# A dense feed-forward's norm, computed while the gate and up weights are being gathered

### Which function is being tuned?

```python
def _layernorm(x, axis=-1, eps=1e-05):
    m = jnp.mean(x, axis=axis, keepdims=True)
    v = jnp.var(x, axis=axis, keepdims=True)
    return (x - m) / jnp.sqrt(v + eps)
...
def _reorder_quantize_x(x, idx):
    scale = jnp.max(jnp.abs(x)) / GLOBAL_DIV
    xr = (x / scale)[:, idx]
    scale_x = jnp.max(jnp.abs(xr), axis=1, keepdims=True) / FP8_MAX
    return (_fp8(xr / scale_x), scale_x, scale)

def _qlinear(qx, scale_x, scale, W, idx, out_idx=None):
    Wr = W[:, idx]
    w_scale = jnp.max(jnp.abs(Wr), axis=1, keepdims=True) / FP8_MAX
    qw = _fp8(Wr / w_scale)
    y = qx * scale_x @ (qw * w_scale).T * scale
...
g = _qlinear(qx, sx, sc, w_gate, up_reorder_index, out_idx=down_reorder_index)
u = _qlinear(qx, sx, sc, w_up, up_reorder_index, out_idx=down_reorder_index)
t = silu(g) * u      # t is quantised in the same way and multiplied by w_down
```

### What does the change do?

The norm's two parts, the one on ScalarE and the one on VectorE, are called earlier in the programs of their engines. On ScalarE it now stands ahead of the copies of layer 1's turned weights and products; on VectorE it stands behind the masks and counts and ahead of the wait for the gathered weights. `norm.wait_tiles` stays where it was.

```diff
             for h in range(HEADS + 1):
                 if h < HEADS:
                     copy_turned(h)
                 if h >= 1:
                     copy_product(h - 1)
-            norm.scalar(a)
...
+            norm.scalar(a)
             for h in range(HEADS + 1):
...
+            norm.vector(v, chain)
             v.wait_ge(gathered, 16 * 2 * IC)
             v.wait_ge(ld1, 80)
...
             chain.mark(v.tensor_scalar(k.down_scale[:, :], k.down_scale[:, :], k.gates[0:TT, 2:3], None,
                                        ALU.mult))
-            norm.vector(v, chain)
             norm.wait_tiles(v, NT)
```

### What did one profiled run look like?

How to read it: one execution, slowest core, us unless ns; L and a number is a source line. 1 busy time by engine, 2 the same in 40 slices (tenths; PEclk the granted TensorE clock), 3 DMA queues, 4 the chain that set the end, 5 groups by cost and what they waited for, 6 DMA issues and landing times. The chain is left out here.

```text
span 3250.0 us, 88342 instructions
## 1 busy us (share of the span) xinstructions
PE 2869.8 (88%) x34660; PEld 2067.2 (64%) x34660; DVE 2343.4 (72%) x3387; ACT 2126.3 (65%) x2836; POOL 1286.1 (40%) x731
## 2 busy tenths in 40 slices
PE   5899999999999999964549899999999999999839
PEld 3466666666666666643334677777777777777729
DVE  4666666666666666649875788888878888888646
ACT  4577777777777777733334676666666666667626
POOL 2222222222222222225530555555555555555522
PEclk8899999999999999976769999999999999999969
DMA  4333333332333333230014211111111111111054
GB/s 109 72 79 79 79 79 80 78 78 73 77 78 79 80 79 79 70 107 1 0 32 181 77 53 52 51 51 51 51 51 44 51 51 51 51 52 45 1 183 138
DMA packets 138107, 225.50 MB, mean 69 GB/s; under 512 B 22593, under 2 KB 98914, under 8 KB 136421
## 3 DMA queue, kind: packets, MB, share of 16 engines
q1 hardware_dynamic: 134885, 214.10, 23.2%
q0 software_dynamic: 2528, 5.05, 0.5%
q10 hardware_dynamic: 288, 0.69, 0.1%
HBM read 117.78 MB, written 22.27 MB: 43 GB/s over the span
## 5 line engine op out<-in xcount | busy, mean ns | idle before, releaser
L2343 POOL TENSOR_TENSOR probs_lo<-probs,probs_hi 125x896 f16<-125x896 f32 x384 | 734.9, 1914 | 659.1 <-ACT probs_hi L2162 659.1
L2156 ACT ACTIVATE probs<-shifted,mask_bias 125x896 f32<-125x896 f32 x384 | 400.1, 1042 | 404.5 <-DVE shifted L2203 375.7
L1067 DVE TENSOR_REDUCE maxima<-psum 112x1 f32<-112x496 f32 (+1 forms) x1024 | 510.0, 544 | 169.9 <-PE psum L846 166.4
L1174 POOL TENSOR_TENSOR kc<-kc,krs 128x1536 f32<-128x1536 f32 x64 | 220.4, 3444 | 735.3 <-ACT krs L1004 735.3
L2267 DVE CUSTOM_DVE_ANT_0 masked<-psum,bias_row 128x1500 bf16<-128x1500 f32 x224 | 385.3, 1720 | 169.2 <-PE psum L2011 160.8
L2058 PE MATMUL psum<-rows_hi,probs_hi 125*128 125x129 f16 x2688 | 478.3, 221 | 19.4 <-DVE rows_all L2211 8.4
L2062 PE MATMUL psum<-rows_hi,probs_lo 125*128 125x129 f16 x2688 | 477.1, 221 | 0.0
L2060 PE MATMUL psum<-rows_lo,probs_hi 125*128 125x128 f16 x2688 | 476.3, 220 | 0.0
L2203 DVE TENSOR_TENSOR shifted<-psum,shift 125x896 f32<-125x896 f32 x384 | 417.5, 1087 | 47.2 <-PE psum L2043 45.5
L1020 ACT ACTIVATE probs<-psum 124x896 f32<-124x896 f32 x384 | 355.2, 925 | 134.4 <-PE psum L832 134.4
L2162 ACT ACTIVATE probs_hi<-shifted,mask_bias 125x896 f16<-125x896 f32 x384 | 394.3, 1027 | 0.0
(11 more groups left out here) (401 smaller groups left out, 5685.4 us busy)
## 6 DMA issues: line engine op xcount, KB each, us to landing
key_stack<-key_hi SPq DMA_DIRECT2D x512, 96.0 KB
key_stack<-key_lo SPq DMA_DIRECT2D x256, 96.0 KB
rows<-in_ctx_dram SPq DMA_DIRECT2D x32, 750.0 KB
bias_row<-bias_scratch SPq DMA_DIRECT2D x32, 750.0 KB, 4.0
rows_raw<-in_ctx_dram SPq DMA_DIRECT2D x96, 248.0 KB
w<-in_L_ffn_w_dram SPq DMA_DIRECT2D x16, 1024.0 KB, 9.2
q_hi_scratch<-q_stage_hi SPq DMA_DIRECT2D x4, 1792.0 KB, 5.7
q_lo_scratch<-q_stage_lo SPq DMA_DIRECT2D x4, 1792.0 KB, 10.5
```

The lines of the kernel that those rows point to most:

```text
L1067: last = v.tensor_reduce(k.maxima[:, m, c:c + 1], k.bank(maxima_bank(m, b), (0, TT), hi - lo, lo), AX.X, ALU.max)
L2156: a.activation(k.probs[j % 2][0:CH1, :, :].rearrange("p h c -> p (h c)"), src, ACT.Exp, bias=bias, scale=SCALE1 / (UP * UP)).then_inc(p_do ...
L2343: g.tensor_tensor(k.probs_lo[j % 3][:, :], k.probs[j % 2][0:CH1, :, :].rearrange("p h c -> p (h c)"), k.probs_hi[j % 3][:, :], ALU.subtrac ...
```

### How fast was the old version?

| | |
|---|---|
| median of three runs | 3253.91 us (3249.71 to 3256.12) |
| the profiled execution's own time | 3251.75 us |
| its span in the trace | 3250.0 us |
| PE busy | 2869.8 us (88%) |
| DVE busy | 2343.4 us (72%) |
| ACT busy | 2126.3 us (65%) |
| POOL busy | 1286.1 us (40%) |
| DVE busy from 1420 to 1460 us | 17.69 of 40 us |
| DVE busy from 1500 to 1540 us | 35.38 of 40 us |
| ACT busy from 1500 to 1540 us | 4.74 of 40 us |

### What was predicted before the run?

VectorE was taken to set the pace in the dense feed-forward's preparation, about 130 us of 3254 us. Savings of 19.5 - 0.5 - 5 = 14 us gave 3240 us, with 3234 to 3247 for 8 in 10.

### Did it help?

New time over old: 0.9957, so close to no change.

The median of five runs is 3239.83 us (3237.57 to 3240.41), against 3253.53 us (3249.71 to 3256.12) before: a ratio of 0.9957, with a 95% interval of 0.9945 to 0.9969. That is 13.7 us less. The profiled execution took 3240.41 us, with a span of 3238.7 us. Both profiled executions lie inside the spread of their runs, so the two spans (11.3 us apart) are compared less well than the stage itself, the preparation of layer 0's feed-forward (`ffn_prepare`). I measure it from GpSimd's first operation in it (line 1345) to the first matmul of the feed-forward (line 1670).

A forecast was written before the change was run, and what follows sets the result against it.

The forecast's parts named there:

- The saving of 19.5 us: In the feed-forward's preparation, VectorE's norm (1504.79 to 1524.29) leaves its old place, where nothing else towards the quantised input moves.
- The cost in the gap: In VectorE's 14.32 us wait, the norm takes 8.2 us plus 6.4 for 16 tiles, near 14.6, overrunning by about 0.5.
- No blocking by the gathers: In VectorE's wait GpSimd only issues gathers, so none of the old tiles' some 5 us of blocking was expected.
- The masks' new place: Beside the spreading of weight scales, GpSimd's four masks of 2.4 us can each hold up one diagonal operation: 5 us.
- The sum: Over the feed-forward's preparation, 19.5 - 0.5 - 5 = 14 us saved, with later stages simply moving forward.
- The way to a slower kernel: Norm and gathers delay weights, products and quantising some 20 us, masks block spreading 9.6: about 3263 us; slower, chance 0.03.

### Why was the prediction right, and where its terms were off?

The kernel became 13.7 us faster, from 3253.53 to 3239.83 us. The layer norm, which stood for 19.5 us on VectorE's path (1504.79 to 1524.29), now fills a wait of 14.3 us for the gathered and loaded weights. 5.55 us of that were given back: GpSimd multiplies the normalised rows by a mask in four long operations (the masks), these start once the rows are there and GpSimd is free, and they now fall beside the spreading of the weight scales over the partitions and hold VectorE's operations there. 19.5 less 5.55 is 13.95 us on VectorE, and the preparation of the feed-forward, in which all this happens, shrank by 13.76 us. With the norm moved early but behind the wait, so that the gap stayed idle, the kernel took 3254.81 us, against 3252.67 for the kernel before beside it: the gain is the gap.

**The saving of 19.5 us.** The prediction said that all of the norm leaves its place, and it did: the copies of the turned weights now follow directly on the last operation of the spreading. It also said that nothing else on the way to the quantised input moves in these 19.5 us. That was too strong: three of the four masks ran in them (from 1514.48), beside the tiles that they held up. With the statistics alone moved early, 7.2 us of the gain came (3245.49 us), against the 7.33 us that they and ScalarE's two steps took in their old place.

**The cost in the gap.** The prediction put the norm at 14.6 us and the overrun of the gap at 0.5 us. This term was mis-sized: the norm took 13.41 us and overran nothing; 0.97 us of waiting are left, and ScalarE's first weight copy came on time (26.65 us into the preparation, against 26.61). The prediction's own 14.6 less the wait of 14.32 would be 0.3, not 0.5. Sixteen tiles need 5.26 us, not 6.4, since consecutive operations of 408 ns start every 0.32 us.

**No blocking by the gathers.** The prediction expected none, as GpSimd only issues gathers then, and none came: the tiles take between 405 and 412 ns, and the gather issues about 0.95 us as before. The Trainium skill (SBUF — State Buffer, section "SBUF: two separate sides") warns that a VectorE operation in a two-port mode keeps GpSimd from writing the descriptors of its transfers. The moved norm doesn't contradict that and doesn't test it: the first tile starts at 1445.36, after the last gather is issued (1443.95 + 0.92). Only the statistics ran beside the issues, and these were not slower. So it stays open what tiles beside gathers would cost.

**The masks' new place.** VectorE spreads the scales by making small diagonal matrices, 128x128 in SBUF, for TensorE. The prediction expected each of GpSimd's four masks to hold up one such diagonal operation and priced that at 5 us. It was 5.55 us. Each mask did hold one, but the first only at its end, as a copy out of PSUM had run beside it until then. The other three held theirs for their whole length: TensorE's diagonals came every 2.30 us in place of some 0.60, and three such steps are 5.1 of the 5.55 us. With the masks kept waiting until the spreading's last matmul, the longest diagonal fell from 2379 to 779 ns and the kernel took 3236.38 us; with each mask cut in two, diagonals came every 1.22 us instead of every 2.30. So the hold lasts as long as the mask that is under way. The Trainium skill (SBUF — State Buffer, section "Who interferes with whom") says of VectorE in a two-port mode beside GpSimd: "Whoever issues first gets the shared pair for the whole instruction", and the other blocks. The held diagonal's 2379 ns beside masks of 2342 ns and the cut masks agree with that; whether the diagonals run in such a mode, no run here shows. The copies out of PSUM were not held: one of 112x768 took 0.96 us beside a mask, as without one.

**The sum.** 19.5 - 0.5 - 5 gave 14, and 19.5 - 0 - 5.55 gives 13.95. Two small errors of opposite sign cancel, so the mechanism was right, but that the forecast of 3240 us came within 0.2 us of the median is luck.

**The way to a slower kernel.** It was said that norm and gathers might hold each other up by some 20 us. VectorE's quantising started 25.55 us into the preparation, against 25.53 before, so nothing of it came about.

### What carries over to other kernels?

A piece of work whose inputs are ready early can be worth its full length when it fits into a wait of its own engine; check that the other engines which feed it are idle then too, here ScalarE for two small steps. Then ask what the piece was holding back: its consumers start earlier as well, and where they hold up the engine that sets the pace, they take a part of the gain back (here 5.55 of 19.5 us). In this kernel GpSimd's masks are best put beside VectorE's copies out of PSUM (the preparation became 4.3 us shorter), or cut into short operations (1.87 us shorter), rather than left whole beside a chain of small SBUF operations that wait for one another.

### What did the runs show of the hardware?

When VectorE's small SBUF operations and GpSimd's masks both stood in line, they took turns, one each: five diagonals took 7.64 us beside whole masks, at 2.30 us from one to the next, and 1.22 us beside masks cut in two. The price of such a collision was then a count of held operations, each at the length of the other engine's operation less the step that it would have taken anyway (three times 2.30 less 0.60 us, 5.1 us), and not a share of a bandwidth. And it follows the operation that happens to be there. With the masks released one operation too early, the first mask made a product of 0.35 us take 2.13. With the norm behind the wait for the gathers, the masks made three kinds of operation on the down weights take 11.14 us, where they took 4.49 beside GpSimd's shorter weight products, and the four masks themselves stretched from 9.24 to 10.44 us.
